# Shorter context ring, two staging buffers for w1, and six block stores moved behind the first pass

### What is the reference?

```python
def _layernorm(x, axis=-1, eps=1e-05): ...

# x, ctx_1024: 32 x 512 x 512 f32; w1: 2048 x 512, w2: 512 x 2048
def _L0_xattn_ref(q, k, v):
    kv = jnp.swapaxes(k * v, 0, 1)
    def step(r, kv_t):
        r = DECAY * r + kv_t          # DECAY = 0.9, along the 512 rows of a block
        return (r, r)
    ...
    return q * jnp.swapaxes(rs, 0, 1)

def _L0_ffn_ref(x, w1, b1, w2, b2):   # one uint8 scale for all of an activation,
    ...                               # one int8 scale for each row of a weight
    h = jax.nn.relu(quant_linear(x, w1, b1))
    return quant_linear(h, w2, b2)

x = x + _L0_xattn_ref(_layernorm(x, axis=-1), ctx_1024, ctx_1024)
x = x + _L0_ffn_ref(_layernorm(x, axis=-1), L0_ffn_w1, L0_ffn_b1, L0_ffn_w2, L0_ffn_b2)
```

### Which lines change?

The context ring shrinks from 6 to 4 buffers. The two freed areas of 1 MiB become a pair of w1 staging buffers, and the former single staging buffer holds two buffers of rounded w1 in f16; TensorE turns w1 from there and not out of w1T, and GpSimd waits for the turn of two parts before. In iteration j the queue now first stores block j - 1, then loads x of block j + 6 and the context of block j + 4. Blocks 21 to 25 are stored within this loop; the last six blocks, 26 to 31, are stored in the second pass, each ahead of the hidden stores of the block with the same place in the order of processing. The semaphores of w1 and w2 loads are merged into one pair.

```diff
--- before.py
+++ after.py
@@ -33,10 +33,11 @@
 UNIT = 2.0 ** -24
 PER_UNIT = 2.0 ** 24
 XS = 11
-CS = 6
+CS = 4
 RING = 8
 XLEAD = 4
-LEAD = 7
+LATE = 6
+LEAD = 6
 BIAS_AT = 21
 W2_AT = 5
 HELD = 2
@@ -72,6 +73,7 @@
     order_b = [b for n in range(XS - NX, XS) for b in parked if b % XS == n]
     order_b += [b for b in parked if b not in order_b]
     order_b += list(range(NB - XS))
+    late = list(range(NB - LATE, NB))
     held = list(range(NB - HELD, NB))
     stored = list(range(NB - HELD))
     copied = stored + held
@@ -198,7 +200,8 @@
         hq = [xq[:, n * S:(n + 1) * S] for n in range(HQ)]
         g1 = [arena[:, n * D:(n + 1) * D] for n in range(NI)]
         ct = [arena[:, (1 + n) * ROW:(2 + n) * ROW].rearrange("p (i d) -> p i d", i=NI) for n in range(CS)]
-        w1_stage = arena[:, 7 * ROW:8 * ROW]
+        w_stage = [arena[:, (5 + n) * ROW:(6 + n) * ROW] for n in range(2)]
+        w_ints = [arena[:, 7 * ROW + n * (ROW // 2):7 * ROW + (n + 1) * (ROW // 2)].bitcast(F16) for n in range(2)]
         w2_stage = [arena[:, (8 + n) * ROW:(9 + n) * ROW] for n in range(2)]
         w2_place = [order_b.index(parked[n + 1]) for n in range(2)]
         assert [parked[n + 1] % XS for n in range(2)] == [0, 1]
@@ -228,8 +231,7 @@
         stats2_in = sem("stats2_in")
         stats2_ready = sem("stats2_ready")
         x2_stored = [sem(f"x2_stored{n}") for n in range(XS)]
-        w1_loaded = sem("w1_loaded")
-        w2_loaded = [sem(f"w2_loaded{n}") for n in range(2)]
+        w_loaded = [sem(f"w_loaded{n}") for n in range(2)]
         b_loaded = sem("b_loaded")
         w_scale = sem("w_scale")
         w_int = sem("w_int")
@@ -334,8 +336,8 @@
                 sp.dma_start(xt[j % XS], x_rows[j]).then_inc(x_loaded[j % XS], 16)
 
             def load_w1(k):
-                wait_count(sp, w_int, k)
-                sp.dma_start(w1_stage.rearrange("p (c d) -> p c d", c=4), w1_rows[:, 4 * k:4 * k + 4, :]).then_inc(w1_loaded, 16)
+                wait_count(sp, w_int, k - 1)
+                sp.dma_start(w_stage[k % 2].rearrange("p (c d) -> p c d", c=4), w1_rows[:, 4 * k:4 * k + 4, :]).then_inc(w_loaded[k % 2], 16)
 
             def load_w2(k):
                 if k < 2:
@@ -343,7 +345,7 @@
                     x2_is_stored(sp, parked[k + 1])
                 else:
                     sp.wait_ge(w_int, NQ + k - 1)
-                sp.dma_start(w2_stage[k % 2], w2_rows[:, k, :]).then_inc(w2_loaded[k % 2], 16)
+                sp.dma_start(w2_stage[k % 2], w2_rows[:, k, :]).then_inc(w_loaded[k % 2], 16)
 
             def store_x2(b):
                 sp.wait_ge(x2_done, tile_at[(b, NI - 1)] + 1)
@@ -362,19 +364,22 @@
                 load_x(j + 1)
             sp.dma_start(brow[:, :], b1_rows).then_inc(b_loaded, 16)
             sp.dma_start(brow2[:, :], b2_rows).then_inc(b_loaded, 16)
+            load_x(CS + 1)
             for j in range(NB):
+                if j > 0 and j - 1 not in late:
+                    store_x2(j - 1)
                 if j + LEAD < NB:
                     load_x(j + LEAD)
                 for k in weights_at(j + 2):
                     load_w1(k)
                 if j + CS < NB:
                     load_ctx(j + CS)
-                if j >= 2 and j - 2 not in parked:
-                    store_x2(j - 2)
-            for b in parked:
-                store_x2(b)
+            if NB - 1 not in late:
+                store_x2(NB - 1)
 
             for n, b in enumerate(stored):
+                if order_b[b] in late:
+                    store_x2(order_b[b])
                 for q in range(0, NP2, 2):
                     c = copy_index(b, q)
                     sp.wait_ge(h_copied, c + 2)
@@ -486,10 +491,11 @@
 
             def round_w1(k):
                 gp.wait_ge(w_scale, k + 1)
-                for f in range(4 * k, 4 * k + 4):
-                    at = (f - 4 * k) * D
-                    last = gp.tensor_scalar(w1T[:, :, f * P:(f + 1) * P], w1_stage[:, at:at + D].rearrange("p (a d) -> p a d", a=KD),
-                                            isw[0][:, f:f + 1], UNIT, ALU.mult, ALU.mult)
+                wait_count(gp, w_turned, 2 * (k - 1))
+                for c in range(4):
+                    part = slice(c * D, (c + 1) * D)
+                    last = gp.tensor_scalar(w_ints[k % 2][:, part], w_stage[k % 2][:, part], isw[0][:, k * 4 + c:k * 4 + c + 1],
+                                            UNIT, ALU.mult, ALU.mult)
                 last.then_inc(w_int, 1)
 
             def round_w2(k):
@@ -658,11 +664,8 @@
             def weight_scales(w, k):
                 rows = (4, 1)[w]
                 part = slice(k * rows, (k + 1) * rows)
-                if w == 0:
-                    dve.wait_ge(w1_loaded, 16 * (k + 1))
-                else:
-                    dve.wait_ge(w2_loaded[k % 2], 16 * (k // 2 + 1))
-                link(dve.tensor_reduce(wmax[w][:, part], (w1_stage if w == 0 else w2_stage[k % 2]).rearrange("p (c d) -> p c d", c=rows), AX.X,
+                dve.wait_ge(w_loaded[k % 2], 16 * ((w * NQ + k) // 2 + 1))
+                link(dve.tensor_reduce(wmax[w][:, part], (w_stage, w2_stage)[w][k % 2].rearrange("p (c d) -> p c d", c=rows), AX.X,
                                        ALU.max, apply_absolute_value=True))
                 link(dve.tensor_scalar(sw[w][:, part], wmax[w][:, part], Q_EPS, 1.0 / 127.0, ALU.max, ALU.mult))
                 dve.reciprocal(isw[w][:, part], sw[w][:, part]).then_inc(w_scale, 1)
@@ -863,8 +866,8 @@
                 for h in range(2):
                     bank = ps[:, 6 + h, :].bitcast(F16)
                     for n in range(8):
-                        f = 4 * k + n % 4
-                        last = pe.transpose(bank[:, n * P:(n + 1) * P], w1T[:, 2 * h + n // 4, f * P:(f + 1) * P], ident_b[:, :])
+                        at = (n % 4) * D + (2 * h + n // 4) * P
+                        last = pe.transpose(bank[:, n * P:(n + 1) * P], w_ints[k % 2][:, at:at + P], ident_b[:, :])
                     last.then_inc(w_turned, 1)
 
             def turn_w2(k, b):
```

### Where does the old version spend its time?

The page is one execution under the profiler, slowest core; times in us unless marked ns, Lnnn a source line. Parts: engine busy times, 40 slices in busy tenths (PEclk is TensorE's granted clock), DMA queues, the critical chain, the costliest instruction groups (busy, mean ns, idle before and its releaser), DMA issues.

```text
span 1214.2 us, 14774 instructions
## 1 busy us (share of the span) xinstructions
PE 1148.8 (95%) x5194; PEld 523.2 (43%) x5194; DVE 869.3 (72%) x1273; ACT 949.5 (78%) x1191; POOL 154.9 (13%) x400
## 2 busy tenths in 40 slices
PE   6988889959999999999999998999999999999998
PEld 2333333324444555444444443344444444444443
DVE  5999999975777887777777777555655555555565
ACT  4988989966777777777777774888888888888784
POOL 3465665550000100000000000000000000000000
PEclk8999999988999999999999999899999999999999
DMA  9999999944679999999999978699999999999996
GB/s 390 417 420 421 421 425 423 358 186 174 282 290 336 416 355 346 354 354 361 359 360 358 359 311 342 264 370 425 423 424 423 423 424 424 423 423 423 423 424 248
DMA packets 63570, 448.72 MB, mean 370 GB/s; under 512 B 6900, under 2 KB 6920, under 8 KB 9480
## 3 DMA queue, kind: packets, MB, share of 16 engines
q1 hardware_dynamic: 51976, 363.89, 72.6%
q10 hardware_dynamic: 11520, 83.89, 18.9%
HBM read 254.81 MB, written 192.94 MB: 369 GB/s over the span
## 4 chain that ended last, share of the span: by engine, by line
PE 77%; DVE 18%; issue 2%; ACT 2%; POOL 1%; DMA 1%; SPq 0%; DVEq 0%; ACTq 0%; POOLq 0%
PE ps L926 37%; PE ps L972 36%; DVE work L677 6%; DVE work L693 5%; DVE xq L687 4%; PE ps L948 2%; DVE work L687 1%; DVE wmax L665 1%; ACT xq L530 1%; DMA xq<-in_x_dram 1%; PE ps L898 0%; PE ps L890 0%; PE ps L874 0%; ACT work L584 0%; ACT xq L632 0%
## 5 line engine op out<-in xcount | busy, mean ns | idle before, releaser
L926 PE MATMUL ps<-xq,w1T 128*128 128x512 f16 x2048 | 450.5, 381 | 1.4 <-DVE xq L774 1.4
L972 PE MATMUL ps<-w2T,xq 128*128 128x512 f16 x2048 | 445.7, 381 | 2.3 <-ACT xq L632 2.0
L765 DVE TENSOR_REDUCE work<-xq 128x2 f32<-128x1024 f32 x255 | 309.7, 1219 | 117.8 <-ACT xq L576 117.7
L632 ACT ACTIVATE xq<-xq,hb,hs 128x512 f16<-128x512 f32 x446 | 321.1, 800 | 68.4 <-PE ps L972 57.9
L576 ACT ACTIVATE xq<-ps 128x1024 f32<-128x1024 f32 x255 | 260.9, 1023 | 128.0 <-PE ps L926 127.7
L972 PEld LDWEIGHTS ps<-w2T,xq 128*128 128x128 f16 x2048 | 200.9, 98 | 247.2 <-ACT xq L632 4.4
L926 PEld LDWEIGHTS ps<-xq,w1T 128*128 128x128 f16 x2048 | 199.5, 98 | 236.8 <-issue 3.5
L821 DVE TENSOR_TENSOR work<-ps,cs_bc 128x512 f32<-128x512 f32 x128 | 88.4, 691 | 183.1 <-PE ps L972 176.4
L890 PE MATMUL ps<-xq,work 128*128 128x512 f32 x256 | 139.4, 631 | 15.8 <-ACT xq L519 15.6
L898 PE MATMUL ps<-xq,work 128*128 128x512 f32 x192 | 104.3, 625 | 25.0 <-ACT xq L530 24.9
L530 ACT ACTIVATE xq<-ps,ones,cs_bc 128x512 f32<-128x512 f32 x128 | 100.2, 783 | 9.8 <-PE ps L898 6.7
(11 more groups left out here) (112 smaller groups left out, 513.4 us busy)
## 6 DMA issues: line engine op xcount, KB each, us to landing
hidden_scratch<-xq SPq DMA_DIRECT2D x120, 1024.0 KB, 6.7
xq<-hidden_scratch SPq DMA_DIRECT2D x104, 1024.0 KB, 26.9
work<-x_scratch ACTq DMA_DIRECT2D x42, 1024.0 KB, 10.4
xq<-in_ctx_dram SPq DMA_DIRECT2D x32, 1024.0 KB, 11.4
xq<-in_x_dram SPq DMA_DIRECT2D x24, 1024.0 KB, 10.2
x_scratch<-xq SPq DMA_DIRECT2D x24, 1024.0 KB, 13.4
out_dram<-work ACTq DMA_DIRECT2D x24, 1024.0 KB, 9.0
w1T<-hidden_scratch SPq DMA_DIRECT2D x16, 1024.0 KB, 27.4
```

What stands on the lines that cost most here:

```text
L632: act.activation(hq[c % HQ], src[:, c % 2, :], ACT.Relu, bias=hb[:, q:q + 1], scale=hs[:, q:q + 1]).then_inc(h_scaled, 1)
L765: dve.tensor_reduce(hmax[:, b * NF + 2 * q:b * NF + 2 * q + 2], src, AX.X, ALU.max).then_inc(kept_maxed, 1)
L926: last = pe.matmul(bank, w1T[:, k, f * P:(f + 1) * P], xq_rows(b, k), start=(k == 0), stop=(k == KD - 1))
L972: last = pe.matmul(acc_bank(s, i), src[:, i * P:(i + 1) * P], w2T[:, q, :], start=first, stop=final)
```

### What were the times without the change?

| | us |
|---|---|
| median of 3 runs | 1215.21 |
| lowest, highest | 1212.44, 1215.98 |
| the profiled execution | 1215.98 |
| its span in the trace | 1214.2 |

### What happened to the run time?

The kernel now needs 0.93% more time.

| | before | after |
|---|---|---|
| median, us | 1215.91 | 1227.15 |
| lowest, highest | 1212.44, 1216.62 | 1222.93, 1229.25 |
| ratio, 95% interval | 1 | 1.0093 [1.0074, 1.0113] |
| span of the profiled execution | 1214.2 | 1224.0 |

What follows compares the result with a forecast made beforehand. The prediction took VectorE to bound the first pass, with DMA nearly a second bound, and TensorE what follows. Nothing gained, 0 to 4 us lost to late tiles: 1215.2 + 1.8 = 1217 us, range 1210 to 1228.

Steps and rivals of the forecast that it cites:

- What bounds the passes: VectorE sets the pace in the first pass; from 300 us on TensorE is busy throughout.
- The w1 part costs nothing: First pass: rounding and turning w1 take as long as before, on GpSimd and TensorE, which have idle time there.
- 94 MiB ahead of the last context load, in time with some 10 us to spare: First pass: 94 MiB instead of 89 at 421 GB/s take some 234 us; squaring began at 245.5 us before.
- Late context tiles cost 0 to 4 us, 1.8 us in the sum: First pass: context tiles of early blocks may arrive a microsecond or two late, losing 0 to 4 us.
- Six stores moved to the second pass are hidden: Six stores of 1 MiB leave the first pass for the product pass, where TensorE hides them.
- The strongest way to the other side: First pass's tail: thinner traffic shortens the 3.7 us context wait and the parked stores' late end, for 1210 us.
- The likeliest case that was forecast: Whole kernel: time within 0.3% of the kernel before, chance 0.54.
- the chance of slower: Whole kernel: slower, chance 0.33, beside 0.13 for faster.

### Why was the prediction wrong in its size and right in its main structure?

The main cause of the measured 0.93% is the context ring of four buffers, and the queue's new order about doubles what it costs. A context load can't be asked for before its buffer comes free. For block 18 of the changed kernel that was 8.6 us before ScalarE was ready for it (144.73 to 153.3 us), while this load, behind a store, an x load and a w1 load, took 12.8 us to land, so ScalarE stood 4.25 us. Its waits for the context grew from 3.7 to 22.5 us in sum. With five buffers the time from asking to use was 17.1 us and the load took 12.4 us; with six, in the kernel before, it was 24.0 us (123.81 to 147.78 us) and 10.3 us. Shown by runs: in the same order of the queue, with w1 as in the kernel before, four buffers gave 1226.25 us (ratio 1.0096), five 1214.60 us (0.9998), six 1215.47 us (1.0002). The ring of four in the old order gave 1220.62 us (1.0051).

- **What bounds the passes: right.** The prediction named VectorE for the first pass and TensorE behind it. That held until the context came late: in the changed kernel the first pass grew by 11.4 us as VectorE waited 10.3 us more for ScalarE, which waited for the context; the stretch from the first product to the third pass kept its length, 483.4 and 482.4 us.
- **The w1 part costs nothing: right.** The changed kernel with this part undone took 1226.25 us (ratio 1.0096 [1.0072, 1.0120]), and with it 1227.15 us (1.0093 [1.0074, 1.0113]): no cost that can be seen.
- **94 MiB ahead of the last context load, in time with some 10 us to spare: the wrong test.** The prediction divided all traffic by the mean rate and asked when the last load could land (by the same sum the kernel before had some 24 us to spare, 89 MiB being through at 222 us). But the last context load was asked for only at 250.2 us, later than the 245.5 us at which it was squared before: free buffers set the time, not the sum of bytes. With five of the stores put back behind the loop (89 MiB) the kernel still took 1225.84 us, and with all of the 94 MiB and a ring of six 1215.47 us.
- **Late context tiles cost 0 to 4 us, 1.8 us in the sum: the term that was mis-sized.** Late context tiles were the right mechanism, but the loss measured 11.2 us. The prediction set 7.5 us of traffic a block beside 7.3 us of VectorE (four times its 1.8 us are 7.2) and took the lateness for something of the early blocks. It never set the time from asking to use beside the time from issue to landing. In the kernel before the median context load took 11.4 us, already more than the 8.6 us that a ring of four left; in the changed kernel the median was 9.2 us, so a usual load was late by little or nothing. The long waits came with the w1 loads, the last of them past the middle of the pass: those that ended at 53.7, 86.8, 121.4 and 157.6 us are 2.7, 3.1, 3.4 and 4.3 us long, and eight smaller ones make the rest of the 19.1 us of waits behind the start. No run took the w1 load itself away.
- **The order of the queue matters only where the ring is short.** The ring of four in the old order cost 0.51%, in the new order 0.96%; the new order with a ring of six 0.02%. Which piece of the order does it (the store one block earlier and ahead of the loads, x one block later, the stores of blocks 21 to 25) stays open: the changed kernel with the store moved behind the loads gave 1.0075 [1.0051, 1.0099], and with the five stores put back behind the loop 1.0090 [1.0074, 1.0107], neither apart from the change's own 1.0093.
- **Six stores moved to the second pass are hidden: right.** The stretch from the first product to the third pass is not longer (482.4 us beside 483.4).
- **The strongest way to the other side, 1210 us by thinner traffic at the pass's end: did not come.** With a ring of six, the new order and the stores moved, the DMA share of the window from 240 to 270 us fell to 0.09 from 0.55, and the time stayed at 1215.47 us. The traffic there was not waited for.

The likeliest case that was forecast, no change within 0.3%, did not come; 1227.15 us lies at the upper end of the stated range, and the chance of slower had been put at a third. No term of the prediction reaches that far: 4 us of late tiles end at about 1219 us, so that the range held the result is luck in part.

In the changed kernel the store, x, w1 and context issued at 142.42 to 144.73 us landed in that order, at about 147.8, 151.3, 154.3 and 157.5 us. The Trainium skill, DMA: Bandwidth & Descriptors, section on queues, rings and completion order, says that on each DMA engine descriptors are consumed in ring order, but that completion is not first-in, first-out for an issuing engine. These four landings agree with the first; they show no case of the second.

### What carries over to other kernels?

Before a ring of buffers is shortened, compare two times of the same buffer: from the instruction that frees it to the next use of its data, and from issue to landing of its load with the largest bundle ahead of it in the queue (here w1 as well, every fourth block). The first must be the longer one for the worst block, not on average. Here four buffers left 8.6 us beside 12.8 us, and the kernel was 0.96% slower in this order of the queue; five left 17.1 us beside 12.4 us, and a sixth bought nothing more (ratios 0.9998 and 1.0002). A total of bytes over bandwidth didn't answer this.

### What did the hardware show that was not expected?

**DMA share can stay near 1.0 while the rate falls.** From 120 to 150 us the kernel before had a share of 1.02 and the changed one 0.98, but the rate fell from 421 to 386 GB/s (stretch, length, busy us of the engines with VectorE's alone in the first line, TensorE's clock, DMA share, GB/s; before, then after):

```profile
120.00:150.00 30.00, 29.50 (x64) 1.00 1.02 421
```

```profile
120.00:150.00 30.00, 24.64 (x61) 10.11 (x62) 26.81 (x57) 25.68 (x33) 16.81 (x43) 0.89 0.98 386
```

In single windows of 2 us of the changed kernel the share was 0.90 to 1.08 at 328 to 332 GB/s:

```profile
144.00:146.00 2.00, 1.00 1.08 328
146.00:148.00 2.00, 1.00 0.90 332
```

So the share can stand near 1.0 while a twelfth of the rate is gone over 30 us, and a fifth in a window of 2 us; why the packets take longer then is not settled by these runs. The Trainium skill, Perfetto Trace Analysis, section on identifying the most-contended engine, calls DMA occupancy misleading and asks for the memory's utilization instead; this trace agrees, with 421 beside 386 GB/s at nearly the same share.

**TensorE's clock fell behind the long waits.** In the first pass of the changed kernel TensorE stood for 3.0 us until the late context was squared, started again at 55.6 us, and from 57 to 59 us it had the lower of its two levels, 1.2 and not 2.4 GHz; after a wait of 3.8 us that ended at 123.3 us it had the lower level from 125 to 131 us. The kernel before, and the one with five buffers in the new order, had the full clock in both stretches (busy us of TensorE, its weight loads, VectorE, ScalarE and GpSimd, clock, DMA share, GB/s; changed, then before):

```profile
57.00:59.00 2.00, 2.00 (x4) 0.96 (x4) 2.00 (x5) 1.73 (x3) 2.00 (x4) 0.50 1.03 434
125.00:131.00 6.00, 5.49 (x7) 2.39 (x8) 5.40 (x12) 3.73 (x6) 4.94 (x12) 0.50 1.02 429
```

```profile
57.00:59.00 2.00, 2.00 (x6) 0.86 (x5) 2.00 (x7) 2.00 (x4) 1.84 (x8) 1.00 1.02 410
125.00:131.00 6.00, 5.63 (x14) 2.06 (x13) 5.93 (x12) 6.00 (x9) 3.54 (x8) 1.00 1.02 430
```

So part of the 11.2 us may be a slower TensorE behind each late load, and not the wait itself. ScalarE's waits for TensorE's sums grew only from 6.7 to 9.5 us in the first pass; how much of that is the clock isn't shown.
